# The last mixing of a two-layer adaLN kernel: warm-ups ahead of a wait, an early sigmoid table, two banks for the value product, operations and stores in halves

## The edit

Some edits hold for all eight mixings, others for the last (`n == 2 * PAIRS - 1`) alone.

- All mixings: DVE waits for `x_ttt` chunk by chunk, each ahead of its own bn_stats. Each normalised tile signals `ln6_hat`, and each transpose waits for its own tile. On PE `begin` of the key comes ahead of the wait, the key product waits for `mix_k` alone, and the `r` product waits for `mix_r`.
- Last mixing: WARM has 12 instead of 8 at key_7, now ahead of the wait. ACT does a Sigmoid of one column of `std6`, whose value nobody reads, behind the two activations of h4 and ahead of the wait for the key. Tiles 0 and 1 of the value product go to bank 5, which is signalled as filled, tiles 2 and 3 to bank 7 (the key has been read), with a semaphore of their own, `val_half`. DVE does its three operations in halves of 256 columns (`last_half`), each half signals `x_final`, and SP stores each half of the last 4 chunks by two DMAs of 64 KB, four in all.

```diff
-    "hT1_0": 4, ... "h4_7": 16, "key_7": 8,
+    "hT1_0": 4, ... "h4_7": 16, "key_7": 12,
@@ PE
                 elif step == MIX_NORM:
                     b = begin(f"h4_{n}")
-                    pe.wait_ge(S["ln6_hat"], n + 1)
                     for t in range(4):
+                        pe.wait_ge(S["ln6_hat"], 4 * n + t + 1)
                         last = nc.tensor.transpose(...)
                 elif step == MIX_IN:
-                    pe.wait_ge(S["mix_ready"], 2 * n + 2)
                     b = begin(f"key_{n}")
+                    pe.wait_ge(S["mix_ready"], 2 * n + 1)
                     end(mm(bank[b], w_kf[:, :], mix_k[:, :], start=True, stop=True), b)
                     b = begin(f"r_{n}")
+                    pe.wait_ge(S["mix_ready"], 2 * n + 2)
@@ PE, MIX_OUT
                     for t in range(4):
+                        if n == 2 * PAIRS - 1 and t == 2:
+                            end(last, b)
+                            b = fills[f"key_{n}"][0]
                         last = mm(bank[b][:, t * D:(t + 1) * D], kact[:, t * 128:(t + 1) * 128], w_vf[:, :], start=True, stop=True)
-                    end(last, b)
+                    if n == 2 * PAIRS - 1:
+                        last.then_inc(S["val_half"], 1)
+                    else:
+                        end(last, b)
@@ ACT
                 elif step == MIX_IN:
+                    if n == 2 * PAIRS - 1:
+                        nc.scalar.activation(std6[:, 0:1], std6[:, 0:1], ACT.Sigmoid)
                     src = filled(act, f"key_{n}")
@@ DVE
+            def last_half(p, n, xh):
+                first, second = (slice(256 * k, 256 * (k + 1)) for k in range(2))
+                o3 = diff_flat.rearrange("p (j d) -> p j d", j=4)
+                val = filled(dve, f"val_{n}")
+                ready(dve, f"r_{n}")
+                ready(dve, f"g_mix_{p}")
+                k = go_on(V.tensor_tensor(diff_flat[:, first], val[:, first], r_sb[:, first], ALU.mult))
+                settled(k)
+                k = go_on(V.tensor_tensor(o3[:, 0:2, :], o3[:, 0:2, :], over(g_mix[:, :], 2), ALU.mult))
+                dve.wait_ge(S["val_half"], 1)
+                val = bank[fills[f"key_{n}"][0]]
+                V.tensor_tensor(diff_flat[:, second], val[:, second], r_sb[:, second], ALU.mult).then_inc(drained(f"val_{n}"), 1)
+                settled(k)
+                V.tensor_tensor(xh[:, 0:2, :], xh[:, 0:2, :], o3[:, 0:2, :], ALU.add).then_inc(S["x_final"], 1)
+                ready(dve, f"val_{n}")
+                link(V.tensor_tensor(o3[:, 2:4, :], o3[:, 2:4, :], over(g_mix[:, :], 2), ALU.mult))
+                V.tensor_tensor(xh[:, 2:4, :], xh[:, 2:4, :], o3[:, 2:4, :], ALU.add).then_inc(S["x_final"], 1)
@@ DVE, MIX_STATS
-                    dve.wait_ge(S["x_ttt"], NJ * p + 4 * half + 4)
                     for j in range(4):
+                        dve.wait_ge(S["x_ttt"], NJ * p + 4 * half + j + 1)
                         k = go_on(V.bn_stats(stats6[:, j, :], xh[:, j, :]))
@@ DVE, MIX_NORM
                     for j in range(4):
-                        last = V.tensor_scalar(hat6[:, j, :], ...)
-                    last.then_inc(S["ln6_hat"], 1)
+                        V.tensor_scalar(hat6[:, j, :], ...).then_inc(S["ln6_hat"], 1)
@@ SP
-            for half in range(2):
-                store(PAIRS - 1, half)
-            sp.wait_ge(out_stored, 64 * PAIRS)
+            store(PAIRS - 1, 0)
+            for quarter in range(2):
+                sp.wait_ge(S["x_final"], 2 * PAIRS + quarter)
+                js = slice(4 + 2 * quarter, 6 + 2 * quarter)
+                for b in range(2):
+                    sp.dma_start(out_dram[2 * (PAIRS - 1) + b, :, js, :],
+                                 xc_pair[64 * b:64 * b + 64, (PAIRS - 1) % 2, js, :]).then_inc(out_stored, 16)
+            sp.wait_ge(out_stored, 64 * PAIRS + 32)
```

More of the change, by code:

```diff
@@ L125 @@
 WARM = {
-    "hT1_0": 4, "kb0_0": 4, "den0_0": 4, "f100_0": 4, "h2T1_0": 8, "umT1_0": 8, "f210_0": 4, "f200_0": 4, "h3T0_0": 2, "kT_17": 4, "kT_33": 4, "o6_3": 8, "zq_63": 4, "r_6": 4, "h4_7": 16, "key_7": 8,
+    "hT1_0": 4, "kb0_0": 4, "den0_0": 4, "f100_0": 4, "h2T1_0": 8, "umT1_0": 8, "f210_0": 4, "f200_0": 4, "h3T0_0": 2, "kT_17": 4, "kT_33": 4, "o6_3": 8, "zq_63": 4, "r_6": 4, "h4_7": 16, "key_7": 12,
 }
@@ L144 @@
     "w_ready", "z_squared", "z_var", "z_std", "scale_ready", "g_hat", "grad_base", "grad_ready", "k_scaled", "dw_done",
-    "zq_squared", "zq_inv", "zq_ready", "att_step", "zq_var", "zq_std", "ln6_var", "ln6_std", "ln6_hat", "mix_ready", "key_ready", "x_ttt", "x_final",
+    "zq_squared", "zq_inv", "zq_ready", "att_step", "zq_var", "zq_std", "ln6_var", "ln6_std", "ln6_hat", "mix_ready", "key_ready", "x_ttt", "x_final", "val_half",
 ]
@@ L1165, in mixing @@
                     for j in range(4):
-                        last = V.tensor_scalar(hat6[:, j, :], xh[:, j, :], mv6[:, j, 0:1], inv6[:, j:j + 1], ALU.subtract, ALU.mult)
-                    last.then_inc(S["ln6_hat"], 1)
+                        V.tensor_scalar(hat6[:, j, :], xh[:, j, :], mv6[:, j, 0:1], inv6[:, j:j + 1], ALU.subtract, ALU.mult).then_inc(S["ln6_hat"], 1)
                 elif step == MIX_SHIFT:
@@ L1181, in mixing @@
                     ready(dve, f"r_{n}")
+                    if n == 2 * PAIRS - 1:
+                        last_half(p, n, xh)
+                        return
                     V.tensor_tensor(diff_flat, filled(dve, f"val_{n}"), r_sb, ALU.mult).then_inc(drained(f"val_{n}"), 1)
```

## The program it belongs to

```python
h = _layernorm(x, axis=-1) * (1 + cb) + sb
x_prev = jnp.concatenate([zeros, h[:, :-1, :]], axis=1)      # the token before
xr = mu_r * h + (1.0 - mu_r) * x_prev
xk = mu_k * h + (1.0 - mu_k) * x_prev
r = sigmoid(xr @ W_r.T)
out = r * (square(relu(xk @ W_k.T)) @ W_v.T)
x = x + gb * out
```

## The kernel as it stood

| what | us |
|---|---|
| three runs | 987.31, 991.24, 993.59 |
| median | 991.24 |
| the profiled execution's own time | 992.39 |
| its span | 990.6 |
| between the two | 1.79 |

### Its profile

One profiled execution on the slowest core, in us unless ns is written; L12 is line 12 of the kernel. 1 busy time (PEld: TensorE's weight loads), 2 busy tenths in 40 slices (PEclk: granted clock), 3 DMA queues, 4 the chain that ended last, 5 costly groups with the idle time before them and its releaser, 6 DMA issues.

```text
span 990.6 us, 27045 instructions
## 1 busy us (share of the span) xinstructions
PE 929.7 (94%) x10914; PEld 707.8 (71%) x10914; DVE 782.9 (79%) x1953; ACT 658.9 (67%) x1246; POOL 334.5 (34%) x434
## 2 busy tenths in 40 slices
PE   6699899999999989999999999999999999999995
PEld 5466566686787776677778786677778776777873
DVE  3955549977978778987789869897888958888973
ACT  3453345789666576698756576699766567787762
POOL 1970002233341421224342322233441334455451
PEclk9889979999999999999999999999999989999998
DMA  9000010000000010000000010000000000000000
GB/s 335 12 2 1 1 43 2 2 2 1 3 1 3 12 44 1 2 2 2 2 13 2 12 33 12 1 3 2 3 12 2 12 12 13 1 4 13 3 1 21
DMA packets 15831, 16.03 MB, mean 16 GB/s; under 512 B 2013, under 2 KB 14301, under 8 KB 15325
## 3 DMA queue, kind: packets, MB, share of 16 engines
q1 hardware_dynamic: 15709, 14.31, 4.7%
HBM read 10.12 MB, written 2.10 MB: 12 GB/s over the span
## 4 chain that ended last, share of the span: by engine, by line
PE 77%; DVE 10%; ACT 8%; issue 2%; DMA 1%; POOL 1%; ACTq 0%; SPq 0%; POOLq 0%; DVEq 0%
PE ps L532 12%; PE ps L593 6%; PE ps L599 5%; PE ps L525 5%; PE ps L617 5%; PE ps L587 5%; PE ps L576 5%; PE ps L507 3%; PE ps L514 3%; PE ps L481 3%; PE ps L472 3%; PE ps L504 2%; PE ps L434 1%; PE ps L586 1%; PE ps L337 1%
## 5 line engine op out<-in xcount | busy, mean ns | idle before, releaser
L1324 POOL TENSOR_TENSOR gbase<-zhat,gamma 128x512 f32<-128x512 f32 x64 | 81.7, 1276 | 321.0 <-DVE scl L1116 313.6
L1332 POOL TENSOR_TENSOR zq_sqq<-zq_sqq,qinv 128x512 f32<-128x512 f32 x64 | 68.4, 1070 | 252.9 <-DVE qinv L1140 248.9
L593 PEld LDWEIGHTS ps<-grad,k_sc 64*65 64x65 f32 x2048 | 66.9, 137 | 23.0 <-issue 20.1
L779 ACT COPY w_sb<-ps 65x1024 f32<-65x1024 f32 x66 | 66.4, 1006 | 23.9 <-PE ps L593 20.3
L532 PEld LDWEIGHTS ps<-w_sb,keys 65*64 65x64 f32 x2048 | 66.0, 139 | 21.2 <-issue 12.9
L532 PE MATMUL ps<-w_sb,keys 65*64 65x64 f32 x2048 | 73.4, 225 | 6.0 <-ACT keys L787 4.3
L593 PE MATMUL ps<-grad,k_sc 64*65 64x64 f32 x2048 | 75.1, 223 | 1.8 <-DVE grad L1134 1.8
L532 PEld LDWEIGHTS ps<-w_sb,queries 65*64 65x64 f32 x2048 | 65.1, 138 | 15.9 <-issue 7.7
L532 PE MATMUL ps<-w_sb,queries 65*64 65x64 f32 x2048 | 72.6, 224 | 3.4 <-DVE feats L1006 1.2
L599 PEld LDWEIGHTS ps<-h,pack_ttt 128*128 128x128 f32 x512 | 64.0, 194 | 11.8 <-issue 6.4
L576 PE MATMUL ps<-pack_ttt,h 128*128 128x512 f32 x128 | 69.8, 632 | 1.9 <-DVE feats L1006 1.3
(11 more groups left out here) (244 smaller groups left out, 2341.8 us busy)
## 6 DMA issues: line engine op xcount, KB each, us to landing
x<-in_x SPq DMA_DIRECT2D x8, 256.0 KB, 3.2
xc<-x SPq DMA_DIRECT2D x16, 128.0 KB, 2.4
out_x<-xc SPq DMA_DIRECT2D x16, 128.0 KB, 2.4
pack_ttt<-in_ttt SPq DMA_DIRECT2D x1, 1216.0 KB
keys<-in_gam_bet_rows SPq DMA_DIRECT2D x1, 1024.0 KB
w_sb<-in_compose SPq DMA_DIRECT2D x1, 1024.0 KB, 9.0
zq_sqq<-in_wmod SPq DMA_DIRECT2D x1, 768.0 KB, 4.6
pack_expert<-in_expert SPq DMA_DIRECT2D x1, 680.0 KB, 16.1
```

Of the source, the lines that this page charges most:

```text
L593: last = mm(bank[2 * f + c][0:C, h * HD:(h + 1) * HD], k_sc[64 * c:64 * c + 64, HH * f + h, :], grad[64 * c:64 * c + 64, h, :], start=Fals ...
L779: nc.scalar.copy(w_sb[:, f, :, :, :].rearrange("p b h d -> p (b h d)"), ps[0:C, 2 * f:2 * f + 2, :].rearrange("p a c -> p (a c)")).then_in ...
L1324: P.tensor_tensor(gbase[:, cols], zhat[:, cols], gamma2[:, cols], ALU.mult).then_inc(S["g_hat"], 1)
L1332: P.tensor_tensor(heads(zq_hat[:, cols]), heads(zq_hat[:, cols]), per_head(qinv[:, hs]), ALU.mult).then_inc(S["zq_ready"], 1)
```

## Expected

TensorE, busy 94%, bounds most of the kernel; from about 967 us the last mixing's serial chain does. Savings of 7.12 us up to Sigmoid, less later limits, left 6.5: 991.24 - 6.5 = 984.7, range 980.5 to 988.8.

## On the chip

Change in run time: -0.56%.

Over 15 runs of each, the changed kernel takes 986.33 us (979.25 to 988.99), the kernel before 991.24 (982.37 to 996.63). The ratio is 0.9944 with a 95% interval of 0.9923 to 0.9964, so 5.6 us less (3.6 to 7.6), where the medians differ by 4.9. That is within 1%, as forecast, and in its direction; 984.7 was predicted. The profiled execution has a span of 985.0.

What follows compares the result with a forecast made beforehand.

Steps and rivals of the forecast that it cites:

- Statistics and transposes: Last mixing, up to mix_k: waits by chunk save 0.59 us, transposes tile by tile 0.39, together 0.98.
- Warm-ups, clock and mix_r: Last key product: warm-ups ahead of the wait, full clock, no wait for mix_r; ends 5.83 us earlier, 0.98 from before.
- the sum: Step-by-step total for the last mixing: span 984.1 us, 6.5 less, median 984.7; chance 0.68.
- Rival A: Before the last key product: the clock falls all the same, warm-ups take 5.1 us, median 988.0; chance 0.10.
- Table: ScalarE, last mixing: the early table load is hidden, saving 1.30 us before Sigmoid, 7.12 in all there.
- Value product: Last mixing, two banks: VectorE starts at 977.98 instead of 984.94, 6.96 us earlier.
- Operations in halves: VectorE's last three operations: 0.42 us per 256 columns; with two banks, 0.23 gained.
- Stores: Last four issues on SP: landing 2.25 us after the fourth; halved stores worth nothing within 0.2.
- over 1001: Whole kernel slower by over 1%; chance 0.02, given as half of the slow side of rival C.
- rival C: Seven other mixings: half-clock stretches move, up to 1.7 us each; chance 0.04 slower, 0.13 faster.
- The prediction's sign for C: Span up to 967 us off by more than 1 us would show that the middle moved.

Runs made afterwards that it cites:

- no_key_warm: Changed kernel without any warm-ups at key_7; 16.89 us from POOL's last addition to the end of the span, against 15.37 in the changed kernel.
- whole_stores: Changed kernel with the last 4 chunks stored by two 128 KB DMAs, operations still halved; 15.18 us from POOL's last addition to span end, against 15.37.
- no_halves: Changed kernel with one bank for the value product, whole operations and whole stores; 15.37 us from POOL's last addition to span end, against 15.37.
- warm_alone: Kernel before with only 12 warm-ups at key_7 put ahead of the wait; 17.52 us from POOL's last addition to span end, against 21.78.
- table_alone: Kernel before with only the dummy sigmoid added; 983.19 us beside 989.83; from POOL's last addition to span end 21.12, against 21.78.
- all_mixings_only: Kernel before with only the edits of all eight mixings, 8 warm-ups still behind the wait; ratio 0.9986; POOL's last addition to span end 19.36 us.

## Afterwards

### Why the prediction was right

Against the mark, step by step:

- Statistics and transposes: 0.98 forecast up to mix_k, 0.90 measured (its end at 6.80 after the mark before, 5.90 after it). bn_stats gave 0.58 for 0.59; the last transpose started 0.06 after its tile and took 0.33, not 0.27, so the transposes gave 0.33 instead of 0.39.
- Warm-ups, clock and mix_r: key product's end 5.83 earlier forecast, 5.74 measured. It starts 0.05 after mix_k, as the sum had it. Rival A, a clock that falls anyway, did not come: with the 12 ahead of the wait the key product takes 1.12 or 1.13 in all of the eight profiles that have them, and no_key_warm shows that the clock falls where they are left out.
- Table: the sigmoid's end 7.12 earlier forecast, 7.16 measured.
- Value product: VectorE's start 6.96 earlier forecast, 6.72 measured. Of the missing 0.24, 0.09 is the key's, and 0.14 stands in the chain: between the first half of the value product and VectorE's product are two wait instructions of its queue, 0.19 in all from the half's end to the start, which the sum had at 0.05:

```profile
978.16 0.70 PE ps L647 x4
978.85 0.04 DVEq L690
978.89 0.05 issue
978.94 0.05 DVEq L690
978.99 0.04 issue
979.03 0.43 DVE diff L1165
```

- Operations in halves: 0.42 each by interpolation, 0.42 in the trace; 2.34 in all, 2.37 forecast.
- Stores: fourth issue forecast 1.1 after VectorE's end, and 1.17 it is; landing 2.25 forecast, 2.06 measured. They were forecast to be worth nothing within 0.2; whole_stores shows that they cost 0.19. Two banks and operations in halves, forecast at 0.23, gave the 0.19 between no_halves and whole_stores.

The forecast in one number came from adding this to the median: 984.7, measured 986.3. The difference of 1.6 isn't in the tail (6.4 for 6.5) and is smaller than the interval's half width, 2.0. So the mechanism and the size of each step are shown by the tail; that the time came so close is in part luck. The forecast stood on the median of three runs, 987.31 to 993.59, which happened to equal that of fifteen; another three could have put it several us off. One chance had no sum behind it: over 1001 would take nine or ten more stretches at 1.7 us each, not the few that rival C speaks of.

**What stays open** is the body. Rival C put its scatter into the edits of the seven other mixings. But before, warm_alone and table_alone differ only in the last mixing, and their bodies are 968.8, 969.1 and 960.3. The prediction's sign for C, a span up to 967 that is off by more than 1 us, could therefore not have told C from scatter. A fixed mark shows where the scatter lies, the first matmul of line 532, with which layer 1 of the first pair begins its scan. Window and timeline, before:

```profile
0.00:150.00 150.00, 124.71 (x831) 86.56 (x831) 84.31 (x279) 62.80 (x112) 48.30 (x85) 0.91 0.19 65
143.27 1.15 PE L532 MATMUL ps<-w_sb,keys 65*64 65x64 f32 x32
```

table_alone:

```profile
0.00:150.00 150.00, 124.55 (x906) 87.75 (x906) 90.74 (x297) 67.08 (x120) 51.45 (x88) 0.95 0.20 65
134.51 1.15 PE L532 MATMUL ps<-w_sb,keys 65*64 65x64 f32 x32
```

table_alone is 8.8 us ahead there already, which is all of the 8.5 between the bodies; from 150 to 955 us both have a granted clock of 0.99. The table of the experiments has the same for all 13 profiles: at 0.95 in the first 150 us the body is 960.3 or 963.3, at 0.92 it is 965.0 or 968.0, and from 0.89 to 0.91 it is 967.4 to 970.8, with the edits of the seven mixings or without. So the scatter of the time, some 10 us from run to run, goes with the clock of layer 0 of the first pair, whatever the kernel. It is read from the profiles and was not tested by an experiment. Nor does the clock explain it whole: 150 us at 0.91 instead of 0.95 lose some 6 us, an estimate, of the 8.8.

### What to carry to other kernels

Put warm-ups ahead of the wait they are to bridge, and size them to end just before it: here 12 fit, none cost 1.5 us and 24 cost 2.1, since they stand in line ahead of the work. Warm-ups behind the wait are worse than none: with 8 of them the key product ended 2.3 later. Ask of each saving on one engine what the other input of the next step does: the early table was worth 0.6 to 0.7 alone and 1.1 beside the split value product. Halve a last store only where the halves don't queue behind each other at the issuer; and judge an edit of a few us at a kernel's end by its distance from a fixed mark in the trace, as the body scatters by more than the edit is worth.

### What was not expected of the hardware

- Two stores of 128 KB issued at once landed 2.5 (SP) and 2.9 us (ScalarE) after issue, against 2.4 for each when SP issued them 0.64 apart, so the second issue, 0.63 us earlier, brought 0.11.
- An issue of the same store costs ScalarE 0.72 to 0.74 us, SP 0.60.
- Sigmoid can start 0.1 us before Square has ended (977.92, with Square from 977.38 for 0.63); it reads and writes other data than Square does. The sum had it start behind Square.
- The length of a pause alone does not settle what the clock does. It fell 1.5 us after the last transpose in no_key_warm, 2.4 after it in the kernel before and 3.2 after it in all_mixings_only; pauses of 2.86 us (no_key_warm) and 2.77 (all_mixings_only) brought 6.8 and 3.4 us at the half clock, though TensorE did other things behind them. So the 1.5 us that 12 warm-ups were worth is the price of one such fall, in one profile.
